# Context and small weights handed over transposed and in partition order, and fold scales from norms summed by TensorE, in a two-block attention and feed-forward kernel

## The chip, the cores and the metric

The kernel runs on one core of one Trainium2 chip. The metric is the device time of one execution in microseconds. Three timed runs of the kernel before gave 551.06, 551.45 and 552.51 us, median 551.45. The profile is of one further execution, which took 552.02 us; its span from the first to the last recorded instruction is 550.2 us, so 1.8 us lie around the span. The last digit of the times has no weight: the three runs lie 0.26% apart.

## The reference

The input `x` is [4, 1024, 256], the context is [4, 77, 256], everything in float32. Four residual blocks follow one another:

```python
x = x + _L0_xattn_ref(_layernorm(x), ctx_1024, mask_BxS2_bk0, Wq, bq, Wk, bk, Wv, bv, Wo, bo)   # one head, 256 wide
x = x + _L0_ffn_ref(_layernorm(x), W_r, W_k, W_v, mu_r, mu_k)      # mixes each token with the one before it
x = x + _L1_xattn_ref(_layernorm(x), ctx_1024, ctx_1024, mask, Wq, Wk, Wv, Wo)      # 16 heads of 64
x = x + _L1_ffn_ref(_layernorm(x), clip_x, clip_down, w_gate, w_up, w_down)         # fake-quantised, 704 wide
```

The first feed-forward block is `sigmoid(xr @ W_r.T) * (square(relu(xk @ W_k.T)) @ W_v.T)`, with `xr = mu_r * x + (1 - mu_r) * x_prev` and `xk` likewise. The 16-head attention has no biases; the quantised block rounds activations to integers with one scale for the whole tensor.

## The kernel before

The 4096 tokens are 32 tiles of 128. Up to `steps1` the kernel does the first two blocks, tile by tile in a software pipeline: `for s in range(-2, 35)` each engine runs its own `step(s)`, in which it works on tile s (attention of block 0), s+1 (its layer norm and scores), s-1 (second layer norm) and s-2 and s-3 (feed-forward). Every engine has its order written out by hand, and semaphores connect them. After that come `steps3` (16-head attention) and the quantised feed-forward.

Ahead of and among the first steps lies set-up work, in named units. A unit is filled by TensorE into a PSUM bank (`fill(name)`) and emptied by ScalarE or VectorE (`empty(name)`, ScalarE where `on_scalar` says so). There are three sorts. Transposes: TensorE multiplies a block with the identity, because `nc.tensor.matmul` contracts over the partitions; `ctx0`, `ctx1` turn the context, `vectors` turns ten rows of biases and mixing factors into columns, `weight_T` makes `Wq0`, `Wr`, `Wk`, `Wv` and the four `Wq1_k`. Products of block 0: `K0`, `K1`, `V0`, `V1`, then `G0`, `G1` (queries' weights times keys), `row` and `VW0` to `VW3`. Products of the 16-head block: `key0` to `key7` and `value0` to `value7`, one per pair of heads. The units in `EARLY` are filled before the first step, in the order `ctx0, ctx1, vectors, K0, K1, Wq0, V0, G0, G1, row`; the others in the steps -1 to 10.

From step 3 on, one of 32 folds a step (`fold_of`) turns keys and values into folded weights in two float16 parts, a high one by ScalarE (`high_parts`) and the rest by VectorE (`low_parts`). The first fold needs a power-of-two scale that keeps all of them inside float16. Before, VectorE takes largest absolute values: `weight_bounds` makes 16 reductions of 128x512, four for each of the weights Wk1, Wq1, Wv1 and Wo1, spread over the steps -2 to 2 by hand, and one over the context. In step 3 TensorE transposes the 17 columns, `largest_bounds` reduces them, TensorE spreads them to all partitions, and `fold_scales` makes eight dependent VectorE instructions of them, each waiting for the one before:

```python
if s == 3:
    pe.wait_ge(*emptied(unit_at["value2"]))
    pe.wait_ge(n0["bounds_found"], NB + 1)
    nc.tensor.transpose(banks[7][0:NB, 0:P], bounds, ident[:, :])
```

ScalarE's first `high_parts(1)` waits for the end of `fold_scales`. The loads of all inputs are issued by SyncE's queue in one order, without waits; ScalarE's queue issues the vectors, the mask and a bias. The weights come as `(c p) n -> p c n`, so each partition reads two runs.

In the rows, TensorE's matmuls of all kinds carry L1623, transposes of weights L1641, of the attention probabilities L1685 (one at the head of each step from 0 on: it marks the step), of the normalised tiles L1707 and L1714. L1271 is the VectorE instruction that adds the attention's result to the tile, once per step. L1101 is a bound, L1131 to L1133 are `largest_bounds`, L1146 to L1154 `fold_scales`, L859 the first high part, L830 ScalarE's evacuation of a transposed weight, L872 that of the transposed probabilities, L911 block 0's exponential, L1297 and L1304 the addition of the mask and the row maximum ahead of it, L699 GpSimd's power to -0.5.

## Time and profile before

| | |
|---|---|
| timed runs, median (lowest to highest) | 551.45 us (551.06 to 552.51) |
| profiled execution, its own time | 552.02 us |
| its span | 550.2 us |
| busy in the span: TensorE, weight load, VectorE | 494.8, 343.9, 466.5 us |
| busy in the span: ScalarE, GpSimd | 379.9, 346.1 us |
| TensorE clock granted, mean of the span | 0.975 |
| first two blocks (steps -2 to 34) | from the start to some 200 us |
| 16-head attention | some 200 to 454 us |
| quantised feed-forward | some 454 us to the end |

Busy times of one engine may be added; those of different engines lie beside one another. A busy TensorE is not one at its peak, since matmuls are pipelined and their ends are modelled. Times in rows count from the start of the span; "x16" after a row means that 16 instructions were merged into it. A float32 matmul shows as two records, so a transpose of a 256-wide tile (two blocks) is x2 and a product with two chunks x4. A row's idle time in brackets is what the engine waited before it, and the engine and line that released it.

### The profile page before, as it was taken

The numbers are of one execution on the slowest core, as the hardware profiler recorded it, in microseconds if no ns is written. First come the engines' busy times: TensorE is split into PE (matmuls) and PEld (weight loads), VectorE is DVE, ScalarE is ACT, GpSimd is POOL, SyncE is SP. The second block draws the span as 40 slices with busy tenths as digits, with TensorE's granted clock in tenths as the row PEclk, the third lists the DMA queues.
The fourth block names the chain that finished last, engine by engine and source line by source line (L and its number), as shares of the span: only waits on it lengthen the run. The fifth ranks groups of instructions, "written<-read, shape, count | busy, mean of one in ns | idle before, by whom it ended". The sixth has DMA issues, their size and how long they took to land. (4 is left out here: it accounts for less than half of the span.)

```text
span 550.2 us, 11176 instructions
## 1 busy us (share of the span) xinstructions
PE 494.8 (90%) x3192; PEld 343.9 (62%) x3192; DVE 466.5 (85%) x1364; ACT 379.9 (69%) x1058; POOL 346.1 (63%) x459
## 2 busy tenths in 40 slices
PE   6988999999999987998898999999999856998395
PEld 5776777778777763565565666666666543333283
DVE  2888888999999977889897989989989746999775
ACT  2353545555655656798897888888888715999490
POOL 1123544565555543879788988998989832999230
PEclk9999999999999998899999999999999996999789
DMA  7950012022042065555878675665666642341398
GB/s 254 353 182 2 14 27 40 1 40 40 2 77 39 8 191 106 106 113 116 156 159 137 114 116 106 116 118 113 117 114 116 93 87 56 79 97 39 127 328 281
DMA packets 153263, 60.25 MB, mean 110 GB/s; under 512 B 136021, under 2 KB 148979, under 8 KB 153203
## 3 DMA queue, kind: packets, MB, share of 16 engines
q1 hardware_dynamic: 149295, 50.46, 43.0%
q0 software_dynamic: 3600, 8.91, 4.7%
q8 instruction: 26, 0.43, 0.3%
q10 hardware_dynamic: 308, 0.18, 0.2%
q14 instruction: 34, 0.28, 0.2%
HBM read 13.00 MB, written 4.19 MB: 31 GB/s over the span
## 5 line engine op out<-in xcount | busy, mean ns | idle before, releaser
L1623 PE MATMUL bank<-arena,work 128*128 128x256 f16 (+2 forms) x1536 | 216.5, 299 | 17.7 <-DMA work<-work 16.2
L1623 PEld LDWEIGHTS bank<-arena,work 128*128 128x128 f16 x1536 | 147.3, 98 | 84.5 <-issue 14.5
L1623 PE MATMUL bank<-work 128*128 128x128 f32 (+3 forms) x704 | 124.2, 324 | 2.0 <-POOL work L691 2.0
L1623 PEld LDWEIGHTS bank<-work 128*128 128x128 f32 (+1 forms) x704 | 99.0, 191 | 10.1 <-POOL work L691 3.4
L723 POOL TENSOR_TENSOR work<-work,small 128x770 f32<-128x770 f32 (+1 forms) x63 | 76.2, 1230 | 17.8 <-ACT small L984 17.4
L732 POOL TENSOR_TENSOR work<-work 128x770 f16<-128x770 f32 (+1 forms) x62 | 82.8, 1357 | 6.3 <-ACT work L979 6.1
L959 ACT ACTIVATE work<-bank,small 128x77 f32<-128x77 f32 x160 | 64.1, 413 | 1.1
L1379 DVE TENSOR_REDUCE small<-bank 128x5 f32<-128x385 f32 (+1 forms) x96 | 55.3, 577 | 9.5 <-PE bank L1623 9.3
L1206 DVE BATCH_NORM_STATS2 small<-x_sb 128x6 f32<-128x256 f32 x128 | 51.1, 417 | 1.2 <-DMA x_sb<-in_x 0.5
L979 ACT ACTIVATE work<-work 128x770 f16<-128x770 f32 (+1 forms) x64 | 46.0, 719 | 2.2 <-DVE work L1419 1.4
L1389 DVE TENSOR_TENSOR work<-bank,small 128x385 f32<-128x385 f32 x64 | 38.3, 598 | 6.4
L715 POOL TENSOR_TENSOR x_sb<-x_sb,sdrow 128x256 f32<-128x256 f32 x32 | 23.3, 728 | 31.6 <-DVE sdrow L1266 31.6
L968 ACT ACTIVATE work<-work,small 128x385 f32<-128x385 f32 x64 | 41.5, 649 | 0.5 <-DVE work L1389 0.4
L1397 DVE TENSOR_REDUCE small<-work 128x5 f32<-128x385 f32 x64 | 37.7, 590 | 4.8 <-ACT work L968 2.8
L699 POOL TENSOR_TENSOR small<-small 128x2 f32<-128x2 f32 (+1 forms) x34 | 23.1, 681 | 29.4 <-DVE small L1310 26.5
L1246 DVE SCALAR_TENSOR_TENSOR work<-work,small 128x128 f32<-128x128 f32 x128 | 36.6, 347 | 2.0 <-POOL work L685 1.4
L750 POOL TENSOR_TENSOR small<-small 128x2 f32<-128x2 f32 (+1 forms) x37 | 24.8, 671 | 17.6 <-DVE small L1456 12.8
L1539 DVE TENSOR_REDUCE small<-arena 128x1 f32<-128x512 f32 x48 | 30.1, 676 | 2.3 <-POOL arena L791 2.3
L959 ACT ACTIVATION_READ_ACCUMULATOR work<-bank,small 128x1 f32 x160 | 32.0, 200 | 0.0
L1623 PE MATMUL bank<-work,wuT 128*128 128x512 bf16 x96 | 29.5, 390 | 2.6 <-DVE arena L1534 2.6
L1623 PE MATMUL bank<-wdT,work 128*128 128x256 bf16 x192 | 24.9, 293 | 7.6 <-DMA work<-work 5.5
L1623 PE MATMUL bank<-work,wgT 128*128 128x512 bf16 x96 | 29.8, 393 | 1.2 <-DMA work<-work 0.7
(182 smaller groups left out, 886.8 us busy)
## 6 DMA issues: line engine op xcount, KB each, us to landing
work<-work POOLq DMA_DIRECT2D x15, 384.0 KB, 4.0
out_x<-x_sb SPq DMA_DIRECT2D x7, 512.0 KB, 4.2
x_sb<-in_x SPq DMA_DIRECT2D x3, 1024.0 KB, 12.7
work<-work POOLq DMA_DIRECT2D x7, 256.0 KB, 2.3
work<-work SPq DMA_TRANSPOSE x105, 3.5
xn<-xn POOLq DMA_DIRECT2D x3, 384.0 KB, 3.1
arena<-in_L_xattn_Wk SPq DMA_DIRECT2D x1, 1024.0 KB, 10.7
arena<-in_L_xattn_Wq SPq DMA_DIRECT2D x1, 1024.0 KB, 13.2
```

What stands on the lines that cost most here:

```text
L723: nc.gpsimd.tensor_tensor(part, part, rec3s[:, h0:h0 + nh].unsqueeze(2).to_broadcast([P, nh, L]), ALU.mult).then_inc(n["probs3_ready"], 1)
L732: nc.gpsimd.tensor_tensor(P16[i % 2][:, 1, cols_], es[i % 2][:, cols_], P16[i % 2][:, 0, cols_], ALU.subtract).then_inc(n["P16_ready"], 1)
L959: last = nc.scalar.activation(es[s % 2][:, h * L:(h + 1) * L], banks[3 * (s % 2)][:, h * L:(h + 1) * L], ACT.Exp, scale=unscale[:, 0:1], b ...
L968: nc.scalar.activation(part, part, ACT.Exp, scale=unscale[:, 0:1]).then_inc(n["exp3_done"], 1)
L979: nc.scalar.activation(P16[i % 2][:, 0, cols_], es[i % 2][:, cols_], ACT.Copy).then_inc(n["P16_high"], 1)
L1206: v.bn_stats(st, tile(i)).then_inc(n[tag + "_stats"], 1)
L1246: last = v.scalar_tensor_tensor(dst[:, c, :], dx[:, c, :], mu[:, c:c + 1], xT2[:, c, 0:P], ALU.mult, ALU.add)
L1379: v.tensor_reduce(mx3[:, h0:h0 + nh] if q else nmx, banks[3 * (s % 2) + q][:, 0:nh * L] .rearrange("p (h k) -> p h k", h=nh), AX.X, ALU.ma ...
L1389: v.tensor_tensor(es[s % 2][:, h0 * L:(h0 + nh) * L].rearrange("p (h k) -> p h k", h=nh), banks[3 * (s % 2) + q][:, 0:nh * L].rearrange("p ...
L1397: v.tensor_reduce(sum3[:, h0:h0 + nh], es[s % 2][:, h0 * L:(h0 + nh) * L] .rearrange("p (h k) -> p h k", h=nh), AX.X, ALU.add).then_inc(n[ ...
L1539: v.tensor_reduce(hmxv[:, g, m:m + 1], hT[:, m, bass.ds(g * GW, GW)], AX.X, ALU.max, apply_absolute_value=True).then_inc(n["hmax_ready"], 1)
L1623: return nc.tensor.matmul(o_, l, r, start=start, stop=stop)
```

## The change

The kernel's arguments are laid out differently before they are handed over: the context, `Wq0`, `W_r`, `W_k`, `W_v` and `Wq1` come transposed, and these and the other small weights come in the order of the partitions, so that each partition's part is one run; five vectors come as one [128, 10] array. All the transposing units and their evacuations go; the loads go straight to where the transposed copies were. `W_v` still passes through ScalarE once, to be halved. On SyncE's queue the first two tiles of `x` move ahead of `Wq0`. `G0` and `G1` come ahead of `V0` in `EARLY`; the masks of VectorE come after its step -2.

The 17 absolute maxima go. ScalarE squares the context (one instruction) and the four weights (16 instructions of 128x512, each with its sum in a column of `sumsq`) in the steps -1 to 2; TensorE multiplies both by a matrix of ones in step 3; VectorE reduces (`largest_norms`), GpSimd takes the power -0.5 of five columns, and `fold_scales` has three VectorE instructions. TensorE's waits at the head of the steps 2 and 3 change accordingly.

```diff
-        rWq0 = raw(NC * D).rearrange("p (c n) -> p c n", c=NC)
-        rWr = raw(NC * D).rearrange("p (c n) -> p c n", c=NC)
-        rWk = raw(NC * D).rearrange("p (c n) -> p c n", c=NC)
         rWv = raw(NC * D).rearrange("p (c n) -> p c n", c=NC)
-        rWq1 = raw(NC * HD).rearrange("p (c n) -> p c n", c=NC)
-        rctx = raw(B * D).rearrange("p (b n) -> p b n", b=B)
+        squares = raw(NC * BL).rearrange("p (c k) -> p c k", c=NC)
+        unused = [raw(NC * HD // BQ, BF16) for _ in range(4 * BQ)]
...
-        for c in range(NC):
-            unit(f"ctx{c}", c, c == 0, ("ctx_loaded", 16), "copy",
-                 [(rctx[0:L, b, c * P:(c + 1) * P], L, ident[0:L, 0:L]) for b in range(B)], cT[:, c, :], P, 1.0)
-        unit("vectors", 2, False, ("vectors_loaded", 80), "copy", [(vector_rows, 5 * NC, ident[0:5 * NC, 0:5 * NC])],
-             small[:, 0:5 * NC], P, 1.0)
         for c in range(NC):
             unit(f"K{c}", 4 + c, True, ("w_key0_loaded", 16), "K", c)
-        weight_T("Wq0", 3, ("w_query0_loaded", 16), rWq0, WqT0, 1.0)
+        unit("G0", 7, False, ("w_query0_loaded", 16), "G", 0)
+        unit("G1", 1, False, None, "G", 1)
...
-        weight_T("Wr", 5, ("w_ffn0_loaded", 48), rWr, WrT, 1.0)
-        weight_T("Wk", 6, None, rWk, WkT, 1.0)
-        weight_T("Wv", 1, None, rWv, WvT, 0.5)
-        for p, bank in ((1, 7), (2, 2), (3, 7)):
+        for p, bank in ((1, 5), (2, 6), (3, 7)):
             key_unit(p, bank)
-        for k, bank in enumerate((2, 5, 6, 1)):
-            q = 2 * k
-            pieces = [(rWq1[:, c, (q + e) * P:(q + e + 1) * P], P, ident[:, :]) for e in range(2) for c in range(NC)]
-            unit(f"Wq1_{k}", bank, True, ("w_query1_loaded", 16) if k == 0 else None, "copy", pieces,
-                 WqT1[:, q:q + 2, :].rearrange("p q c -> p (q c)"), P, 1.0)
-        key_unit(4, 7)
-        for p, bank in enumerate((5, 7, 6)):
+        key_unit(4, 5)
+        for p, bank in enumerate((6, 5, 7)):
...
-        SCALE_STEPS, FOLD_SCALES = 12, 8
+        SCALE_STEPS, FOLD_SCALES = 10, 6
...
-            load(rctx[0:L, :, :], ctx_in.rearrange("b k n -> k b n"), n0["ctx_loaded"])
-            load(Wk0s, Wk0.rearrange(two, p=P), n0["w_key0_loaded"])
-            load(rWq0, Wq0.rearrange(two, p=P), n0["w_query0_loaded"])
+            load(cT, ctx_T, n0["ctx_loaded"])
+            load(Wk0s, Wk0, n0["w_key0_loaded"])
             load_x(0, 2, n0["x_head_loaded"])
-            load(Wv0s, Wv0.rearrange(two, p=P), n0["w_value_out0_loaded"])
-            load(Wo0s, Wo0.rearrange(two, p=P), n0["w_value_out0_loaded"])
-            load(Wk1s, Wk1.rearrange(two, p=P), n0["w_key1_loaded"])
+            load(WqT0, Wq0_T, n0["w_query0_loaded"])
+            load(Wv0s, Wv0, n0["w_value_out0_loaded"])
+            load(Wo0s, Wo0, n0["w_value_out0_loaded"])
+            load(Wk1s, Wk1, n0["w_key1_loaded"])
             s = n0["w_ffn0_loaded"]
-            load(rWr, W_r.rearrange(two, p=P), s)
-            load(rWk, W_k.rearrange(two, p=P), s)
-            load(rWv, W_v.rearrange(two, p=P), s)
+            load(WrT, W_r_T, s)
+            load(WkT, W_k_T, s)
+            load(rWv, W_v_T, s)
             load_x(2, TB, n0["x_first_loaded"])
-            load(rWq1, Wq1.rearrange(two, p=P), n0["w_query1_loaded"])
+            load(WqT1, Wq1_T, n0["w_query1_loaded"])
...
+                if s == 3:
+
+                    pool.wait_ge(n0["scale_steps"], 3)
+                    nc.gpsimd.tensor_tensor(inorm, norms, neghalf.to_broadcast([P, NORMS]), ALU.pow).then_inc(n0["norms_inverted"], 1)
...
-            for r, src in enumerate((mu_r, mu_k, bq0, bk0, bv0)):
-                load(vector_rows[r * NC:(r + 1) * NC, :], src.rearrange("(c p) -> c p", p=P), "vectors_loaded")
+            load(small[:, 0:5 * NC], vectors, "vectors_loaded")
...
+            act.wait_ge(n0["ctx_loaded"], 16)
+            nc.scalar.activation(squares, cT, ACT.Square, scale=1.0 / PAIR_TOP).then_inc(n0["ctx_squared"], 1)
+            for name in ("K0", "K1", "V0"):
                 empty(name)
+
+            def square(e, quarters):
+
+                name, w, scale = (("query1", WqT1, 1.0), ("value1", Wv1s, 1.0), ("key1", Wk1s, float(DH) ** -0.5), ("out1", Wo1s, 1.0))[e]
+                flat = w.rearrange("p a n -> p (a n)")
+                words = flat.shape[1] // BQ
+                act.wait_ge(n0[f"w_{name}_loaded"], 16)
+                for q in quarters:
+                    nc.scalar.activation(unused[e * BQ + q], flat[:, q * words:(q + 1) * words], ACT.Square, scale=scale,
+                                         accum_out=sumsq[:, e * BQ + q:e * BQ + q + 1]).then_inc(n0["weights_squared"], 1)
...
+                if s == -1:
+                    square(2, range(0, 2))
                 if s == 0:
-                    for name in ("Wr", "Wk", "Wv"):
-                        empty(name)
+                    act.wait_ge(n0["w_ffn0_loaded"], 48)
+                    nc.scalar.activation(WvT, rWv, ACT.Copy, scale=0.5).then_inc(n0["v_halved"], 1)
+                    square(2, range(2, BQ))
+                    square(0, range(0, 1))
...
                if s == 1:
-                    for k in range(NP // 2):
-                        empty(f"Wq1_{k}")
+                    square(0, range(1, BQ))
...
+                    square(1, range(0, BQ))
+                if s == 2:
+                    square(3, range(0, BQ))
...
+            def masks():
+
+                dve.wait_ge(n0["mask_bias_loaded"], 32)
+                v.tensor_copy(maskf, keep_u8).then_inc(ms, 1)
+                dve.wait_ge(ms, NC + 1)
+                v.tensor_scalar(mask16, maskf, float(D) ** -0.5, None, ALU.mult).then_inc(ms, 1)
+                v.tensor_scalar(maskneg, maskf, -1.0, -MASKED, ALU.add, ALU.mult).then_inc(ms, 1)
+
+            def largest_norms():
+
+                dve.wait_ge(n0["norms_shared"], 1)
+                v.tensor_reduce(norms[:, 0:4], banks[7][:, BL:BL + 4 * BQ].rearrange("p (e q) -> p e q", e=4), AX.X, ALU.add)\
+                    .then_inc(sc, 1)
+                v.tensor_reduce(norms[:, 4:5], banks[7][:, 0:BL], AX.X, ALU.max).then_inc(sc, 1)
+                dve.wait_ge(sc, 2)
+                v.tensor_scalar(norms, norms, TINY, None, ALU.max).then_inc(sc, 1)
...
-                dve.wait_ge(n0["bounds_shared"], 1)
-                shared = banks[7][:, 2 * P:2 * P + NB]
-                schain(v.tensor_reduce(boundsa[:, 0:4], shared[:, 0:4 * BQ].rearrange("p (e q) -> p e q", e=4), AX.X, ALU.max))
-                schain(v.tensor_copy(boundsa[:, 4:5], shared[:, 4 * BQ:NB]))
-                schain(v.tensor_tensor(btmp, boundsa[:, 0:2], boundsa[:, 2:4], ALU.mult))
-                schain(v.tensor_scalar(btmp, btmp, boundsa[:, 4:5], TINY, ALU.mult, ALU.max))
-                schain(v.reciprocal(scales, btmp))
-                schain(v.tensor_scalar(btmp[:, 0:1], scales[:, 0:1], PAIR_TOP * DH ** 0.5 / (DH * D), SCALE_TOP,
-                                       ALU.mult, ALU.min))
-                schain(v.tensor_scalar(btmp[:, 1:2], scales[:, 1:2], PAIR_TOP / (DH * D), SCALE_TOP, ALU.mult, ALU.min))
+                dve.wait_ge(n0["norms_inverted"], 1)
+                schain(v.tensor_tensor(btmp, inorm[:, 0:2], inorm[:, 2:4], ALU.mult))
+                schain(v.tensor_scalar(btmp, btmp, inorm[:, 4:5], SCALE_TOP, ALU.mult, ALU.min))
...
                     dve.wait_ge(*emptied(unit_at["row"]))
-                    weight_bounds(1, 2)
                 if s == 0:
-                    weight_bounds(3, 4)
                     empty("VW3")
-                    weight_bounds(4, 6)
-                if s == 1:
-                    weight_bounds(7, 10)
-                if s == 2:
-                    weight_bounds(11, 12)
...
+            steps1(step, {FIRST1: masks, NT - 1: first_norm3, NT + 1: second_norm3})
...
-                    pe.wait_ge(*emptied(unit_at["Wq1_3"]))
+                    pe.wait_ge(n0["w_ffn0_loaded"], 48)
+                    pe.wait_ge(n0["w_query1_loaded"], 16)
                 if s == 3:
+                    pe.wait_ge(n0["v_halved"], 1)
                     pe.wait_ge(*emptied(unit_at["value2"]))
-                    pe.wait_ge(n0["bounds_found"], NB + 1)
-                    nc.tensor.transpose(banks[7][0:NB, 0:P], bounds, ident[:, :]).then_inc(n0["bounds_transposed"], 1)
+                    pe.wait_ge(n0["ctx_squared"], 1)
+                    for c in range(NC):
+                        mm(banks[7][:, 0:BL], ones[:, :], squares[:, c, :], c == 0, c == NC - 1)
+                    pe.wait_ge(n0["weights_squared"], 4 * BQ)
+                    mm(banks[7][:, BL:BL + 4 * BQ], ones[:, :], sumsq, True, True).then_inc(n0["norms_shared"], 1)
...
-                    for name in ("VW3", "Wr", "Wk", "Wv"):
-                        fill(name)
-                if s == 1:
-                    for k in range(NP // 2):
-                        fill(f"Wq1_{k}")
+                    fill("VW3")
                 if s == 2:
                     fill("value2")
-                if s == 3:
-                    pe.wait_ge(n0["bounds_maxed"], 2)
-                    mm(banks[7][:, 2 * P:2 * P + NB], ones[0:NB, :], spread[0:NB, 0:NB], True, True).then_inc(n0["bounds_shared"], 1)
...
+def laid_out(np, inputs):
+
+    P_ = 128
+
+    def chunks(a):
+        rows, n = a.shape
+        return a.reshape(rows // P_, P_, n).transpose(1, 0, 2)
+
+    given = {k: np.asarray(v) for k, v in inputs.items()}
+    ctx = given["ctx_1024"]
+    vectors = np.stack([given[k] for k in ("L0_ffn_mu_r", "L0_ffn_mu_k", "L0_xattn_bq", "L0_xattn_bk", "L0_xattn_bv")])
+    laid = {"x": given["x"], "ctx_T": chunks(ctx.reshape(-1, ctx.shape[2]).T),
+            "keep_mask": given["mask_BxS2_bk0"], "add_mask": given["mask_Bx1x1xS2_ff0"],
+            "vectors": vectors.reshape(-1, P_).T, "Wq0_T": chunks(given["L0_xattn_Wq"].T)}
+    for name, key in (("Wk0", "L0_xattn_Wk"), ("Wv0", "L0_xattn_Wv"), ("Wo0", "L0_xattn_Wo")):
+        laid[name] = chunks(given[key])
+    laid["bo0"] = given["L0_xattn_bo"]
+    for name, key in (("W_r_T", "L0_ffn_W_r"), ("W_k_T", "L0_ffn_W_k"), ("W_v_T", "L0_ffn_W_v"), ("Wq1_T", "L1_xattn_Wq")):
+        laid[name] = chunks(given[key].T)
+    for name, key in (("Wk1", "L1_xattn_Wk"), ("Wv1", "L1_xattn_Wv"), ("Wo1", "L1_xattn_Wo")):
+        laid[name] = chunks(given[key])
+    for name in ("clip_x", "clip_down", "w_gate", "w_up", "w_down"):
+        laid[name] = given["L1_ffn_" + name]
+    return {k: np.ascontiguousarray(v) for k, v in laid.items()}
```

## Rows read from the trace of the kernel before

**Rows 1.** VectorE in order of time: start, duration, line, instruction; four steps' L1271.

```profile
22.72 0.48 DVE L1271 SCALAR_TENSOR_TENSOR x_sb<-bank,small,x_sb 128x256 f32<-128x256 f32 x1 [1.58 <-PE bank L1623]
...
44.70 0.47 DVE L1271 SCALAR_TENSOR_TENSOR x_sb<-bank,small,x_sb 128x256 f32<-128x256 f32 x1
...
53.30 0.47 DVE L1271 SCALAR_TENSOR_TENSOR x_sb<-bank,small,x_sb 128x256 f32<-128x256 f32 x1
...
59.15 0.48 DVE L1271 SCALAR_TENSOR_TENSOR x_sb<-bank,small,x_sb 128x256 f32<-128x256 f32 x1
```

**Rows 2.** Step 3: us; busy PE, PEld, DVE, ACT, POOL; clock, DMA, GB/s.

```profile
42.00:51.00 9.00, 6.85 (x38) 4.89 (x38) 7.26 (x31) 2.85 (x9) 2.83 (x5) 1.00 0.01 3
```

**Rows 3.** TensorE in order of time, steps up to 3.

```profile
11.91 1.30 PE L1623 MATMUL bank<-work,arena 128*128 128x308 f32 x4 [1.55 <-DMA arena<-in_L_xattn_Wo]
13.05 3.27 PE L1623 MATMUL bank<-arena 128*128 128x308 f32 x12
16.16 0.38 PE L1714 MATMUL bank<-ident,work 128*128 128x128 f32 x2
...
21.08 0.27 PE L1685 MATMUL bank<-ident,work 128*77 128x128 f32 x1
...
23.60 1.47 PE L1641 MATMUL bank<-ident,arena 128*128 128x128 f32 x12
...
27.43 0.27 PE L1685 MATMUL bank<-ident,work 128*77 128x128 f32 x1
...
29.45 1.91 PE L1641 MATMUL bank<-ident,arena 128*128 128x128 f32 x16
...
33.72 0.27 PE L1685 MATMUL bank<-ident,work 128*77 128x128 f32 x1
...
41.84 0.27 PE L1681 MATMUL bank<-ident,small 128*17 128x128 f32 x1 [1.98 <-DVE small L1101]
```

**Rows 4.** ScalarE in order of time, steps 1 and 2.

```profile
30.20 2.08 ACT L830 ACTIVATE arena<-bank 128x512 f32<-128x512 f32 x4
...
34.25 0.26 ACT L872 ACTIVATE work<-bank 77x128 f32<-77x128 f32 x1
...
38.87 0.36 ACT L911 ACTIVATE work<-work,small 128x77 f32<-128x77 f32 x1 [0.62 <-DVE small L1304]
```

**Rows 5.** ScalarE by line and shape, whole span: count, busy us, mean ns.

```profile
L979 ACT ACTIVATE work<-work 128x462 f16<-128x462 f32 x32 | 18.8, 588 | 1.4 <-DVE work L1419 1.4
...
L821 ACT ACT_TABLE_LOAD x1 | 1.3, 1283 | 3.4 <-issue 3.4
```

**Rows 6.** ScalarE in order of time, accumulating exponentials of the 16-head block.

```profile
302.19 0.41 ACT L959 ACTIVATE work<-bank,small 128x77 f32<-128x77 f32 x1
302.49 0.20 ACT L959 ACTIVATION_READ_ACCUMULATOR work<-bank,small 128x1 f32 x1
302.58 0.41 ACT L959 ACTIVATE work<-bank,small 128x77 f32<-128x77 f32 x1
```

**Rows 7.** VectorE in order of time: the last bounds, then `fold_scales`.

```profile
39.25 2.45 DVE L1101 TENSOR_REDUCE small<-xn 128x1 f32<-128x512 f32 x4
...
45.29 0.18 DVE L1146 TENSOR_REDUCE small<-bank 128x4 f32<-128x16 f32 x1
...
45.89 0.52 DVE L1149 TENSOR_SCALAR small<-small 128x2 f32<-128x2 f32 x1
...
47.02 0.17 DVE L1154 TENSOR_SCALAR small<-small 128x2 int32<-128x2 int32 x1
```

**Rows 8.** Issue of the load of `Wq1` by SyncE's queue.

```profile
8.97 3.45 SPq L532 DMA_DIRECT2D arena<-in_L_xattn_Wq  x1
```

**Rows 9.** Transfers: bytes and us from issue to landing, load of `Wq1`.

```profile
arena<-in_L_xattn_Wq SPq DMA_DIRECT2D x1, 1024.0 KB, 13.2
```

**Rows 10.** GpSimd by line and shape, first 60 us.

```profile
L699 POOL TENSOR_TENSOR small<-small 128x2 f32<-128x2 f32 x5 | 3.5, 697 | 10.0 <-DVE small L1310 9.8
...
L699 POOL TENSOR_TENSOR small<-small 128x1 f32<-128x1 f32 x2 | 1.1, 560 | 15.6 <-DVE small L1310 15.6
```

108 lines of the change are left out of this document (22 added, 86 removed).

## The prediction

> **What bounds the kernel now.** I read the table by engine first: TensorE is busy for 494.8 of 550.2 us and VectorE for 466.5, so no single engine explains the start, where the change lies. The chain of waits is of no help here, since it is followed back only to 433.80 us, in the 16-head attention. So I read the instructions in order of time, engine by engine, with the start of L1271 as the clock of the steps. It starts at 22.72 in step 0 and at 44.70, 53.30 and 59.15 in the steps 3, 4 and 5 [rows 1]. From step 5 on a step takes some 6 us; step 4 came 8.6 us after step 3, and the first tile's transposes only at 16.16 [rows 3]. The reader is to see four places in the rows. Before the first tile TensorE waits 1.55 us for Wo0, and then does V0, G0, G1 and `row` [rows 3]. In steps 0 and 1 it runs without a gap, and 12 and 16 transposes of weights lie in that [rows 3]. At the head of step 3 it waits 1.98 us for VectorE's last bounds, which end at 41.7 [rows 3, 7]. Then `fold_scales` runs from 45.29 to 47.19 [rows 7], and ScalarE's first high part waits for it. No later instruction waits for an absolute time: in step 3 the transfers are down to a share of 0.01 [rows 2], so the loads have landed, and everything behind follows from step to step. So what is gained until the first high part is gained at the end, as long as no step in between takes it back. I work out the new times of the step heads on the clock of this trace.
>
> **The first tile.** V0 starts at 11.91, when Wo0 has landed; its product and the three of G0, G1 and `row` (12 records, 3.27 us, 1.04 from one unit to the next) precede the tile's transposes at 16.16 [rows 3]. Now G0 and G1 stand ahead of V0. TensorE was idle for 1.55 us before V0 and no longer transposes the context, the vectors and Wq0, so G0 and G1 (2.1 us) fit ahead of 11.9 if Wq0 has landed by 9.8. Behind Wo0 stay V0 (1.14) and `row` (1.04): 11.91 + 2.18 = 14.1. The gain is 2.05 us. Bounds: 1.0 if the load of Wq0, now behind the two tiles of x on the queue, holds G0 back by 1 us; 3.6 if Wo0 is there 1.55 us earlier. I take no earlier landing. The masks that move behind VectorE's first step end before G0 is evacuated, in VectorE's idle time; the five small vector loads that become one free ScalarE's queue and are on no path.
>
> How the transfers are spread could alter that. The rows show only that V0 waited for Wo0. The Trainium skill (DMA: Bandwidth & Descriptors, "Why a DMA increments its semaphore by 16 and not by 1") says that a transfer is split over the largest number up to 16 that divides its outer size, so 77 rows of context would use 11 engines, and the new 128 use 16; by that rule Wo0 would land some tenths sooner. No row here shows single engines.
>
> **Step 0.** From 16.16 to the head of step 0 at 21.08 TensorE is busy with V1, scores, VW0, VW1 and key0, none of which changes: 4.92 us, so 19.0. ScalarE's two new squares (1.2 us) delay the exponential of tile 0 to some 17.9, hidden behind those products; without that cover they would cost up to 1.2.
>
> **A square.** Nothing in the trace is a square with its sum. L979 reads SBUF and takes 588 ns for 462 columns [rows 5], so 512 take some 0.63 us. With the sum, the accumulating exponentials start 0.39 apart at 0.41 of their own [rows 6], so I take 0.61 per square. Bounds: 0.52, as the evacuations of 512 columns of Wq1 (2.08 for four [rows 4]), and 0.83, if the 0.20 of the accumulator's reading [rows 6] comes on top of 0.63. The nearest row is the accumulating one, hence 0.61.
>
> **Step 1.** The head was 6.35 us after step 0's. The transposes go: 16 take 1.91 and 12 take 1.47 [rows 3], 0.11 for each, so 12 are worth 1.3. 19.03 + 5.05 = 24.1. ScalarE now has the halving of W_v (0.52) and three squares (1.83) where it had three evacuations, and its exponential of tile 1 ends near 24.1 as well: a tie. The load of Wq1 is needed there at 23.0 and landed at 8.97 + 13.2 = 22.2 [rows 8, 9]; free for 0.8 us.
>
> **Step 2.** The head was 6.29 us later; 16 transposes less are 1.76. But TensorE then waits for ScalarE's copy of the tile, which those transposes covered: ScalarE began its evacuations at 30.20, 0.75 after TensorE began on them [rows 3, 4]; I take 0.65 of it. 24.1 + 4.53 + 0.65 = 29.3. Here ScalarE becomes the bound. Its squares begin 3.35 earlier than the 30.20, at 26.85; three end at 28.7, the exponential and key4 at 29.5, value0 (filled at 29.3) at 29.7, and four squares more at 32.1. Queued behind them is the copy of the transposed probabilities of tile 2, which was at 34.25 [rows 4] and is now at 32.1: the gain shrinks from 4.4 to 2.15. TensorE's attention product and VectorE's addition wait for that copy.
>
> **Step 3.** From that copy to the exponential at 38.87 were 4.62 us [rows 4]; 0.35 of that was TensorE still at value1, now long done (bounds 0 and 0.6). So 36.4, its own 0.35, and the last four squares (2.44): 39.2. TensorE waits for the 16th square at the head of step 3, all of tile 3's work queued behind; its product with the ones comes at 39.3 where the bounds' transpose was at 41.84 [rows 3], gain 2.5. The context's product (four records) lies in the wait before it. `largest_norms` has a reduction over 308 columns that `largest_bounds` had not: between 0.18 for 16 columns and 0.61 for 512 (four in 2.45 us [rows 7]), I take 0.45. Gain 2.1.
>
> **The scale.** Eight dependent instructions took 1.90 us. Three remain: 0.20, the one with a column as operand (L1149 took 0.52, the next began 0.55 later), and 0.17: 0.92 [rows 7]. That saves 1.0; 1.3 if that slow form is not slow on this operand. GpSimd's power is 560 ns on one column and 697 on two [rows 10], so some 1.1 on five; it lies beside VectorE's 2.5 us of mixing, normalising and adding, on an engine that is busy for 2.83 of 9.00 us [rows 2]. GpSimd's copy of tile 2's carried column is queued behind it and is due no earlier. If the power took more than 2.5 us, the excess would be on the path. The clock needs no term: it is granted in full in step 3 with TensorE busy for 6.85 of 9.00 us [rows 2], and the new gap before step 3 is some 2.5 us against 1.98.
>
> **The sum.** 2.15 at tile 2's copy, + 0.35 for value1, less 0.05 of rounding at the ones, less 0.45 for the reduction, + 1.0 for the scale, makes 3.0 to 3.1; I take 3.1. The profiled execution of 552.02 would take 548.9. The median of the three runs is 0.57 below it, so 548.4. VectorE's 16 bounds at 0.61 come to nothing by themselves: they move to ScalarE as 16 squares at 0.61.
>
> **The rivals.**
> (a) The transfers arrive sooner, with runs of 2 and 8 KB instead of 1 and 4. For it: TensorE's wait of 1.55 for Wo0 [rows 3] can go. Against it: the last weights ride on a full queue, and Wq1 is then due at 21.5, before 22.2. Gain 3.1 + 1.55, less up to 0.7: about 547.
> (b) The squares take more, or the start is held back by Wq0. Fourteen squares lie on the path (three in the tie of step 0, seven in step 1, four in step 2), so at 0.83 each they cost 3.1 more and the gain is 0: 551.4. With G0 1 us late alone the gain is 2.1 or less: 549.4. Against it: rows 6.
> (c) Slower: a square needs another activation table than the exponential and the hyperbolic tangent. The trace has a load of 1.283 us at L821 [rows 5] and Exp, Tanh, Relu and Copy of steps -2 to 34 run on it. The three groups of squares in the steps 1 and 2 would need six loads, 7.7 us, against a gain of 3.1: 556.0. It decides from three switches on. Against it: four functions already share a table. The Trainium skill (ScalarE: Activation LUTs, "Table sets: the hidden batching unit") says that the cheap functions are in every set, without naming the square in that list, and puts a switch at some 2.66 us; by that price the case would give 564.
>
> **How the numbers follow.** Forecast 0.56, its own range 547.3 to 549.8 (gain 1.65 to 4.15, from the terms' bounds without their extremes); (a) 0.14; (b) 0.24; (c) 0.06. 0.3% of 551.45 is 1.65 us, about what a measurement of this kernel can tell from no change. Faster is the forecast and (a), 0.70. Of (b), 0.22 lies within 0.3%, and 0.02 is slower with (c): 0.08. The range of 8 in 10 reaches to (a) with part of the extra and nearly through (b): 546.5 to 551.2.
>
> **What would show it.** In the profile of the changed kernel: no L1641-like transposes; the first tile's transposes near 14.1, the heads of the steps 0, 1, 2 near 19.0, 24.1, 29.3; squares 0.61 apart on ScalarE; tile 2's probabilities copied right behind four squares near 32; TensorE waiting for ScalarE near 37 to 39.3; L1271 of the steps 3, 4 and 5 near 42.6, 50.2 and 56.1, and from there the old distances. A second table load before 400 us, squares of 0.8, or a step 2 head later than 31 would make the forecast wrong; a Wo0 at 10.5 would make it too high.

## The result and the profile after

The changed kernel took 546.03 us in the median of its first four runs (544.84 to 547.89), the kernel before 551.98 (551.06 to 554.02). The ratio is 0.989, its 95% interval 0.986 to 0.992: about 6 us less, where 3.1 were forecast, and below the range. Repeated in one series with other kernels it had 546.60 us against 552.35, 5.75 us less. The profiled execution took 545.82 us, its span is 544.0.

The first blocks went almost as worked out. VectorE in order of time, kernel after (start, duration, line, instruction); L1237 is the L1271 of [rows 1], L1104 the new reduction of `largest_norms`, L1118 to L1120 the new `fold_scales`:

```profile
20.36 0.48 DVE L1237 SCALAR_TENSOR_TENSOR x_sb<-bank,small,x_sb 128x256 f32<-128x256 f32 x1 [1.25 <-PE bank L1573]
...
41.56 0.47 DVE L1104 TENSOR_REDUCE small<-bank 128x1 f32<-128x308 f32 x1
...
44.25 0.48 DVE L1237 SCALAR_TENSOR_TENSOR x_sb<-bank,small,x_sb 128x256 f32<-128x256 f32 x1
44.64 0.51 DVE L1118 TENSOR_TENSOR small<-small 128x2 f32<-128x2 f32 x1
45.19 0.23 DVE L1119 TENSOR_SCALAR small<-small 128x2 f32<-128x2 f32 x1
45.45 0.51 DVE L1120 TENSOR_SCALAR small<-small 128x2 int32<-128x2 int32 x1
...
51.69 0.47 DVE L1237 SCALAR_TENSOR_TENSOR x_sb<-bank,small,x_sb 128x256 f32<-128x256 f32 x1
...
57.54 0.48 DVE L1237 SCALAR_TENSOR_TENSOR x_sb<-bank,small,x_sb 128x256 f32<-128x256 f32 x1
```

TensorE in order of time, kernel after. These rows answer [rows 3]: the first tile's transposes (L1663), the heads of the steps 0, 1 and 2 (L1634), the wait for tile 2's copy, the 16 products of k, and the product with the ones in the place of the bounds' transpose:

```profile
13.81 0.38 PE L1663 MATMUL bank<-ident,work 128*128 128x128 f32 x2
...
18.72 0.27 PE L1634 MATMUL bank<-ident,work 128*77 128x128 f32 x1
...
23.77 0.28 PE L1634 MATMUL bank<-ident,work 128*77 128x128 f32 x1
...
29.07 0.30 PE L1634 MATMUL bank<-ident,work 128*77 128x128 f32 x1
...
32.34 0.70 PE L1573 MATMUL bank<-work 77*128 77x256 f32 x2 [1.85 <-ACT work L859]
...
34.81 3.55 PE L1573 MATMUL bank<-work 128*128 128x128 f32 x16
...
41.04 0.39 PE L1573 MATMUL bank<-small,ones 128*128 128x16 f32 x2 [0.73 <-ACT arena L830]
```

ScalarE in order of time, kernel after: the last of four squares (L830) with its sum, and the copy of tile 2's probabilities behind it (that of [rows 4] at 34.25):

```profile
31.41 0.61 ACT L830 ACTIVATE arena<-xn 128x512 bf16<-128x512 f32 x1
31.93 0.19 ACT L830 ACTIVATION_READ_ACCUMULATOR arena<-xn 128x1 f32 x1
32.02 0.26 ACT L859 ACTIVATE work<-bank 77x128 f32<-77x128 f32 x1
```

All starts up to that copy are within 0.35 us of the forecast. Then the steps 3 to 5 come 1.4 to 1.7 us behind it, because TensorE ran at half clock for a while: the same 16 products took 3.55 us here and 2.37 in the repeat below. Here are two stretches of the kernel after (us; busy PE, PEld, DVE, ACT, POOL; granted clock, DMA share, GB/s), and step 3 in the manner of [rows 2]:

```profile
34.00:38.00 4.00, 4.00 (x18) 3.55 (x17) 0.64 (x5) 0.98 (x3) 1.22 (x2) 0.59 0.02 6
38.00:44.00 6.00, 4.53 (x21) 2.57 (x19) 3.04 (x14) 3.44 (x12) 2.05 (x3) 1.00 0.00 0
...
42.00:51.00 9.00, 7.25 (x40) 5.06 (x38) 8.05 (x33) 3.66 (x11) 4.09 (x7) 1.00 0.00 0
```

So in this profile the first five steps gave only 59.15 - 57.54 = 1.61 us [rows 1], and yet the span is 6.2 us shorter. More than half of the gain lies behind the last line that the change touched, much of it hundreds of microseconds behind. One such place is the down-projection. The chain of waits of the kernel before (start, us, what). The first piece is the wait for the last transposing transfer of the 16-head attention, the second that for the quantised activations that the transfers of L806 widen for the down-projection:

```profile
445.70 4.67 DMA work<-work
...
518.28 4.65 DMA work<-work
```

The chain of the kernel after has this in the place of the second piece, and TensorE's work in the place of the first:

```profile
513.57 2.57 DMA work<-work
```

VectorE's first and fifth scaled product of the down-projection (L1604 before, L1554 after; each row here merges up to four of the 32) are 6.86 us apart before and 3.31 after, but after, a later gap is wider, 4.96 us between the rows at 520.73 and 525.69:

```profile
519.29 1.42 DVE L1604 TENSOR_TENSOR work<-bank,sdrow 128x256 f32<-128x256 f32 x4 [1.05 <-PE bank L1623]
...
526.15 1.09 DVE L1604 TENSOR_TENSOR work<-bank,sdrow 128x256 f32<-128x256 f32 x3 [4.25 <-PE bank L1623]
```

```profile
514.72 1.66 DVE L1554 TENSOR_TENSOR work<-bank,sdrow 128x256 f32<-128x256 f32 x4 [1.19 <-PE bank L1573]
...
518.03 1.42 DVE L1554 TENSOR_TENSOR work<-bank,sdrow 128x256 f32<-128x256 f32 x4 [0.45 <-PE bank L1573]
520.73 1.42 DVE L1554 TENSOR_TENSOR work<-bank,sdrow 128x256 f32<-128x256 f32 x4
525.69 1.42 DVE L1554 TENSOR_TENSOR work<-bank,sdrow 128x256 f32<-128x256 f32 x4 [2.35 <-PE bank L1573]
```

The other place is the end of the 16-head attention: its last two additions (L1430 before, L1380 after) are 5.85 us apart before and 4.03 after. From the last addition to the end the two profiles take 98.8 and 97.7 us. The two places together make 3.0 of the 6.2 us, the steps up to 5 make 1.6, and the rest lies in between.

### The profile page after: what moved, and what is told of

It is laid out like the page before. It is cut to its first block and busy times, and to the rows that moved or that the text cites. A ratio compares the mean times of both kernels' runs of the same rounds, so it can differ in the third digit from the quotient of the medians.

```text
span 544.0 us, 11095 instructions
## 1 busy us (share of the span) xinstructions
PE 491.2 (90%) x3154; PEld 340.4 (63%) x3154; DVE 455.2 (84%) x1340; ACT 386.3 (71%) x1083; POOL 347.5 (64%) x460
## 5 line engine op out<-in xcount | busy, mean ns | idle before, releaser
L1573 PEld LDWEIGHTS bank<-work 128*128 128x128 f32 (+1 forms) x704 | 100.3, 194 | 13.3 <-POOL work L667 3.4
L952 ACT ACTIVATION_READ_ACCUMULATOR work<-bank,small 128x1 f32 x160 | 32.1, 201 | 0.0
L661 POOL TENSOR_TENSOR work<-work 128x256 f32<-128x256 f32 x32 | 19.6, 612 | 17.5 <-ACT work L884 17.5
```

What stands on the lines that cost most here:

```text
L952: last = nc.scalar.activation(es[s % 2][:, h * L:(h + 1) * L], banks[3 * (s % 2)][:, h * L:(h + 1) * L], ACT.Exp, scale=unscale[:, 0:1], b ...
L1573: return nc.tensor.matmul(o_, l, r, start=start, stop=stop)
```

## The experiments

Two questions: is the step working right (first series), and what made the gain behind the first blocks (second and third series)? Each series has its own runs of the kernel before on the same chip.

### First series: the parts of the change (kernel before: 552.35 us)

**after_again and before_again** are the two kernels once more, for the scatter of profiles.

> The changed kernel once more. Theory S (the steps' terms): the first two blocks end 1.6 us sooner than before where the TensorE clock falls in step 2, as in its first profile, and some 3.1 where it does not; the other 4.5 us that its first profile showed behind step 34 come from where the clock's half stretches fall and are not the change's, so that with more rounds its gain comes out at 3 to 5 us. Theory L (later): something that the change shifted, such as the columns of the small tile, makes the 16-head attention itself 2 us shorter in every execution; then the gain stays at 6 and the attention's distance from first to last L1430 is again near 211.0 against 213.5.

> The kernel before against itself: ratio 1.000 within 0.3%. Its second profile says how far the sections of one program wander: theory S expects the transition and the attention to differ from the first profile by 1 us or more each with the first two blocks equal within 0.1; theory L expects 213.5 us again for the attention (within 0.3) and half stretches of the clock in the same places.

Measured: 546.60 us, ratio 0.9895 (0.9867 to 0.9923), and 553.22 us, ratio 1.0007 (0.9989 to 1.0025). Neither theory held as it was written. The gain stayed near 6 us, where S had 3 to 5. L wanted a shorter attention in every execution, but from its first to its last addition it takes 220.0 and 218.9 us in the two profiles of before, 217.5 and 218.9 in those of after. In the repeat of after no half clock fell into the first steps: the addition of step 5 comes at 56.18, a gain of 2.97 against [rows 1], where 3.1 had been worked out. In the repeat of before a half clock did, and the steps are 2.41 us late; the lines behind TensorE's two waits show it, 4.01 us for the 12 records that took 3.27 in [rows 3]:

```profile
12.63 2.30 PE L1623 MATMUL bank<-work,arena 128*128 128x308 f32 x4 [1.81 <-DMA arena<-in_L_xattn_Wo]
14.73 4.01 PE L1623 MATMUL bank<-arena 128*128 128x308 f32 x12
```

The long waits came back in it: 4.53 us at 447.41 and 4.08 at 520.13 on the chain, the additions 5.67 apart, the scaled products 5.91. From the last addition to the end the repeats take 98.7 and 97.7.

**layout_only** has the new layouts, and the old bounds on VectorE (16 reductions, transpose, eight steps of `fold_scales`) instead of the squares.

```diff
@@ ScalarE
-                    square(1, range(0, BQ))
-                if s == 2:
-                    square(3, range(0, BQ))
...
@@ VectorE
+                v.tensor_reduce(bounds[0:w.shape[0], at_:at_ + 1], w, AX.X, ALU.max, apply_absolute_value=True).then_inc(bf, 1)
```

> The changed layout and order, but the scales from VectorE's 17 largest absolute values as before; no squares. Theory S: ScalarE's squares are what holds step 2 back, so without them the copy of tile 2's probabilities comes near 29.6 instead of 32.0, the last bound ends near 36.6, and L1271 of step 4 is 4.5 to 5 us sooner than before: this one beats the changed kernel by 1.5 to 3 us. Rival N (the norms bring the gain): VectorE's bounds hold the steps back as before, step 4 is at most 2.3 us sooner than before, and it is slower than the changed kernel by 1 us or more.

Measured: 549.55 us, ratio 0.9935 (0.9909 to 0.9961). I had it beat the whole change; it is 3 us slower. VectorE's first bound now waits for Wk1, with the normalising of the first tile behind it, and at the head of step 3 TensorE waits as in [rows 3], only sooner. VectorE, then TensorE, of layout_only:

```profile
13.29 0.69 DVE L1076 TENSOR_REDUCE small<-arena 128x1 f32<-128x512 f32 x1 [3.04 <-DMA arena<-in_Wk]
```

```profile
40.33 0.27 PE L1654 MATMUL bank<-ident,small 128*17 128x128 f32 x1 [1.98 <-DVE small L1076]
```

By the medians all but the bounds gives 2.8 us of the 5.75, and moving them off VectorE the other 3, though the two intervals overlap a little. Of the 2.8, only 1.2 are there by step 5 of its profile, at 57.96 (a half clock lies from 41.3 to 48.2); the rest lies far behind, as with the whole change.

**squares_spread** moves the squares of the last two groups (Wv1 and Wo1) into ScalarE's pauses of step 2. In the kernel after, those of Wv1 stand ahead of tile 2's copy and those of Wo1 at the end of the step.

```diff
@@ ScalarE, step(s)
                     empty("value1")
+                    square(1, range(0, 2))
...
                 if s == 2:
+                    square(1, range(2, BQ))
                     empty("value2")
+                    square(3, range(0, 1))
...
                     nc.scalar.activation(kr, banks[1][:, 0:D], ACT.Relu).then_inc(n["relu_ready"], 1)
+                if s == 2:
+                    square(3, range(1, 2))
...
                     empty("value0")
-                    square(1, range(0, BQ))
                 if s == 2:
-                    square(3, range(0, BQ))
+                    square(3, range(2, BQ))
```

> The changed kernel with the eight squares of Wv1 and Wo1 moved into ScalarE's waits of step 2: two behind value1, two ahead of value2, one behind it, one behind the relu, two behind the exponential. Theory S: tile 2's probabilities are copied near 29.5, the 16th square ends near 37 instead of 40.8, step 4 is 5 to 6 us sooner than before (3 to 4 sooner than in the changed kernel), whose time it beats by about as much. Rival: TensorE or VectorE is late next, and less than 1 us of that is left at step 5.

Measured: 544.07 us (543.74 to 545.23), ratio 0.9849 (0.9826 to 0.9871), better than both kernels. Tile 2's copy goes out at 29.64 and the addition of step 5 comes at 53.92, 2.26 us ahead of after_again. ScalarE of squares_spread:

```profile
29.64 0.26 ACT L859 ACTIVATE work<-bank 77x128 f32<-77x128 f32 x1
```

### Second series: fetches, clock, squares (kernel before: 551.59 us)

What could reach from the first steps to 518 us? The trace has one thing that depends on how many instructions came before: the queue named q8, of the kind "instruction", brings packets of 16 KB, 26 of them in the kernel before, 25 in the kernel after, which has 38 matmul records and 38 weight loads less. I take them for TensorE's instructions: it has 6384 records before, one packet for some 250, and no other engine has more than a quarter of that. Transfers in the 6 us around the wait of 4.65 us (kernel before, 517 to 523 us), by queue (packets, MB, share), then issues and us to landing:

```profile
q0 software_dynamic: 665, 1.85, 89.0%
q8 instruction: 1, 0.02, 1.0%
...
work<-work POOLq DMA_DIRECT2D x4, 384.0 KB, 5.3
```

The same of the kernel after (512 to 518 us), without a q8 packet:

```profile
q0 software_dynamic: 647, 1.79, 85.5%
...
work<-work POOLq DMA_DIRECT2D x4, 384.0 KB, 3.3
```

The single packets of the trace have that one start at 520.6 and take 0.96 us on one of the 16 DMA engines, where a 3 KB packet of the widening takes 0.14. At 447.8, inside the wait of 4.67 us, another takes 1.18 us, among 256-byte packets of 0.02. Behind it the transfer's last packets trickle, from 448.9 to 449.7 in this row of the kernel before (GB/s in 40 slices of 445 to 451 us):

```profile
GB/s 208 207 112 9 119 203 213 113 7 0 0 0 26 195 225 212 210 200 323 175 31 0 0 0 0 0 7 7 9 12 9 2 0 0 0 0 0 0 0 0
```

**after_padded**: 38 more transposes at the start, so that TensorE's stream is as long as before.

```diff
-            for _ in range(WARM):
+            for _ in range(8):
                 nc.tensor.transpose(banks[7][:, 0:P], ident[:, :], ident[:, :])
+            for _ in range(WARM - 8 + 38):
+                nc.tensor.transpose(banks[7][0:1, 0:P], ident[:, 0:1], ident[:, :])
```

> The changed kernel with 38 more small transposes (one column each) among TensorE's opening ones, so that TensorE's instruction stream is again as long before each point as in the kernel before: the change had taken out 38 matmul records and as many weight loads. Theory (the gain behind the first blocks comes from where TensorE's 16 KB instruction fetches fall): 1.8 us at the last attention tile and 1.5 to 2 us in the down-projection come back; the gain against the kernel before falls from 5.8 to about 3, the ratio to about 0.995, and a fetch lies again inside the last transposing transfer (landing over 4 us behind its issue). Rival (something else of the change, not the length of the stream): ratio as after_again, 0.9895, and the last attention tile 1.8 us early as there.

Measured: 552.57 us, ratio 1.0017 (0.9994 to 1.0039): the whole gain is gone, more than I said. A one-column float32 transpose takes 0.13 us, as 46 of them last 6.06 us, so the start itself is later and a half clock falls in behind it: step 5 at 60.83, 4.65 after after_again. That alone would take most of the gain, so the median does not test the fetches. The profile does: behind step 5 nothing is gained either. From there to the end it takes 491.6 us, as the kernel before (491.1), where after_again takes 488.9. Both waits are back, 4.40 us at 448.20 and 4.74 at 520.57, with packets of q8 at 450.3 and 522.1.

**after_filled** and **before_filled** test the clock: spare transposes in TensorE's waits, 14 behind tile 2's scores and 12 ahead of V0.

```diff
@@ after_filled, s == 2, behind value1
+                    pe.wait_ge(*emptied(unit_at["key3"]))
+                    for _ in range(14):
+                        nc.tensor.transpose(banks[7][:, 0:P], ident[:, :], ident[:, :])
@@ before_filled, ahead of V0
+                    for _ in range(12):
+                        nc.tensor.transpose(banks[6][:, 0:P], ident[:, :], ident[:, :])
```

> The changed kernel with 14 spare 128x128 transposes behind tile 2's scores, where TensorE stood 1.85 us waiting for ScalarE's copy. Theory (the halved clock at 33.9 to 37.3 us came of that pause and makes the wide spread of the times): no stretch at half clock before the first high part, VectorE's addition of the fifth step near 56.2 in every profile, a median 0.5 to 1 us under after_again's 546.6 and a narrower spread. Rival (the halved clock falls by chance, whatever TensorE does there): median and spread as after_again.

> The kernel before with 12 spare 128x128 transposes ahead of V0, in TensorE's wait for Wo0. Theory (that wait, and the one for Wq, halve the clock at 12.8 to 16.2 us in part of the executions, 2.4 us when it falls): no such stretch, median about 1 us under the kernel before, ratio 0.998, narrower spread. Rival: no difference of the clock, ratio 1.000. V0 starts at 11.9 with either, as Wo0 lands then.

Measured: 546.51 us (544.0 to 548.41), ratio 0.9908 (0.9877 to 0.994), and 550.61 us, ratio 0.998 (0.9953 to 1.0006). The filled kernel after is no faster than after_again and scatters as widely, so the half clock of the first steps isn't what spreads the times. before_filled came out as I said, but it doesn't show what I said: its profile has a half clock from 52 to 55 us all the same, and its 12 pairs moved the fetches, too. In the table below it stands with the others by where its fetches fall.

**squares_short** takes each square over 16 of 512 columns; most of the norm sums are left out.

```diff
-  nc.scalar.activation(unused[e * BQ + q], flat[:, q * words:(q + 1) * words], ACT.Square, ...
+  nc.scalar.activation(unused[e * BQ + q][:, 0:16], flat[:, q * words:q * words + 16], ACT.Square, ...
```

> The changed kernel with each of the 16 squares taken over 16 of its 512 columns: it leaves out most of the norm sums, so its output is not the reference's. Theory (the squares stand in front of tile 2's copy of the probabilities on ScalarE and hold TensorE): a square falls from 0.62 to about 0.2 us, the copy of tile 2's probabilities starts near 29.6 in place of 32.0, TensorE's pause of 1.85 us goes, the fifth step's addition comes at 54 or sooner (56.2 in after_again), ratio near 0.985. Rival (the squares are free, the step waits for the tiles anyhow): the fifth step's addition stays near 56.2 and the ratio at 0.9895.

Measured: 542.25 us, ratio 0.9853 (0.9818 to 0.9888); tile 2's copy at 30.39, step 5 at 53.27, 2.91 sooner than after_again. The squares are on the path and cost 2.9 us of it; squares_spread had hidden 2.3 of these with all the sums made. Against layout_only, where VectorE makes bounds instead, the squares still win by 3 us.

### Third series: moving the fetches alone (kernel before: 551.41 us)

**before_shift38 and before_shift64** give the kernel before more work: 38 or 64 spare transposes in a wait of TensorE.

```diff
@@ kernel before, TensorE, step3(s)
+                    if s == 1:
+                        for _ in range(38):       # 64 in the other
+                            nc.tensor.transpose(attn3[0:1, 0:P // 2].bitcast(BF16), identb[:, 0:1], identb[:, :])
                     pe.wait_ge(*landed("xT3_ready", s))
```

> The kernel before with 38 spare one-column bf16 transposes in TensorE's 3.30 us wait ahead of the second tile of the second attention (at 218 us): work that the wait should cover, and 38 more pairs of instructions before every later point. Theory (where TensorE's 16 KB instruction fetches fall costs or gives microseconds): the fetches at 447.8 and 520.6 us come some 38 pairs earlier in the program and leave the two last transfers of the attention and of the down-projection; the last attention tile comes up to 1.8 us and the down-projection's widened tiles about 3.5 us sooner, the kernel with MORE work is 2 to 4 us faster, ratio 0.993 to 0.996. Rival (the fetches don't matter): ratio 1.000, or above by what of the transposes isn't covered.

> As before_shift38, with 64 spare transposes. Fetch theory: the fetches lie 64 pairs earlier in the program, again outside the two transfers: also 2 to 4 us faster than the kernel before, less about 1 us that the wait of 3.3 us doesn't cover. Rival: ratio 1.000 to 1.002.

Measured: 549.26 us, ratio 0.9961 (0.9939 to 0.9984), and 550.40 us, ratio 0.9985 (0.9962 to 1.0009). The kernel with 38 useless transposes is faster than without. With 64 it is not clearly so: the median is 1.0 us below, the interval holds 1, and the 2 to 4 us less 1 that I expected of it aren't there, although in its profile (548.62, its lowest time of twelve) both waits are gone. The two pieces of its chain that answer to those shown of before:

```profile
445.58 2.90 DMA work<-work
...
516.72 2.57 DMA work<-work
```

**after_late** gives the kernel after 38 spare transposes between attention and feed-forward part, at 450 us.

```diff
+            for _ in range(38):
+                nc.tensor.transpose(banks[7][0:1, 0:P // 2].bitcast(BF16), identb[:, 0:1], identb[:, :])
             share_max(n["xmax_spread"], n["xmax_steps"])
```

> The changed kernel with 38 spare one-column bf16 transposes in TensorE's 3.9 us wait between the second attention and the feed-forward part (at 446 to 450 us), so that the program is as long as before from there on, and as short as after until there. Fetch theory: the 1.8 us at the last attention tile stay, the gain in the down-projection (a jump of 3.5, net 1.5 to 2 us) goes, the fetch falls again inside the late transfer near 516; ratio about 0.993 where after_again had 0.9895. Rival: as after_again, 0.9895.

Measured: 548.29 us, ratio 0.9930 (0.9904 to 0.9957), the number expected; but its interval overlaps that of after_again. Its chain waits again at the down-projection, where a packet of q8 starts at 517.5, and the last two additions of the attention stay 4.03 apart:

```profile
515.88 4.03 DMA work<-work
```

And yet the place where the fetch was put back isn't where the profile is longer. From the last addition to the end it takes 97.3 us, where after and after_again take 97.7; its span is 1.7 longer than that of after_again, and 1.5 of these lie in the attention's last tile but one, under a half clock (0.51 granted from 440.6 to 444.1). So that its ratio met the expectation is in part luck.

The fourteen profiles side by side. Columns: start of a packet of q8 inside the last transposing transfer and inside the second of the widening transfers, the one at 518.28 before ("none": no packet in that transfer); the last two additions of the attention apart; first to fifth scaled product of the down-projection; us from the last addition to the end, and from the addition of step 5 to the end.

| kernel | q8 inside the two | attention | down | last addition to end | step 5 to end |
|---|---|---|---|---|---|
| before | 447.8 / 520.6 | 5.85 | 6.86 | 98.8 | 491.1 |
| before_again | 449.5 / 521.9 | 5.67 | 5.91 | 98.7 | 490.1 |
| after_padded | 450.3 / 522.1 | 5.33 | 6.91 | 98.8 | 491.6 |
| before_filled | 448.5 / none (519.8, ahead of it) | 5.13 | 3.45 | 96.7 | 488.7 |
| after_late | none / 517.5 | 4.03 | 5.11 | 97.3 | 490.7 |
| before_shift38 | none (442.6, ahead of it) / none | 4.92 | 3.31 | 97.1 | 488.1 |
| before_shift64 | none / none | 4.07 | 3.60 | 96.7 | 487.8 |
| after, after_again, after_filled | none / none | 4.03 | 3.30 to 3.36 | 97.7 to 97.8 | 486.5 to 489.1 |
| layout_only, squares_spread | none / none | 4.03 | 3.32, 3.54 | 97.3, 96.4 | 489.6, 489.0 |
| spread_v_first, squares_short | none / none | 4.03 | 3.31, 3.42 | 97.6, 97.1 | 485.8, 486.4 |

The scaled products are 5.1 us or more apart in the four profiles with a packet inside that transfer, and 3.6 or less in the ten others. The last additions are over 5.1 apart in the four with a packet inside the last transposing transfer. The transfers themselves part the same way. The widening one takes 4.03 to 4.74 us with a packet and 2.55 to 2.64 without, the transposing one 3.95 to 4.67 with and 2.90 to 2.93 without.

"None" doesn't mean that the down-projection is free of fetches. In the kernel after, one starts at 520.8, inside the next widening transfers (issued from 518.03 on), which take 5.62, 5.10 and 5.87 us; in before_shift38, with the same stores beside them and no packet until 533.4, they take 3.55, 3.05 and 3.88. Views of after, 518 to 524 us:

```profile
q8 instruction: 1, 0.02, 1.0%
issues: line engine op xcount, KB each, median us to landing
out_x<-x_sb SPq DMA_DIRECT2D x3, 512.0 KB, 5.1
work<-work POOLq DMA_DIRECT2D x4, 384.0 KB, 5.5
```

The clock has a part as well. Where the scaled products are 5.91 to 6.91 apart, TensorE went to half clock in that wait or right behind it (522.3 to 525.7 before, 0.50 granted; 524.8 to 528.2 in before_again); in after_late it did not, and there they are 5.11 apart.

**spread_v_first** is squares_spread with V0 ahead of G0 and G1.

```diff
+        unit("V0", 6, True, ("w_value_out0_loaded", 32), "V", 0)
         unit("G0", 7, False, ("w_query0_loaded", 16), "G", 0)
         unit("G1", 1, False, None, "G", 1)
-        unit("V0", 6, True, ("w_value_out0_loaded", 32), "V", 0)
```

> The kernel with the squares spread over ScalarE's pauses (ratio 0.9849) with V0 besides ahead of G0 and G1 among TensorE's first units. V0's weights land at 11.7 us, G0's transposed Wq at 9.6: if the first tile's chain goes by G and the score, V0 ahead holds G0 back by about 2 us and the kernel is slower by that (ratio 0.988); if it goes by V0 and VW0, a gain of up to 1 us (ratio 0.983). I take the first at 0.6.

Measured: 544.54 us, ratio 0.9884 (0.9850 to 0.9919), against its own runs of before. Its additions of the first steps come 2.9 us after those of squares_spread in the profile, part of it under a half clock (0.57 granted between 12 and 16 us). So V0 ahead of G0 doesn't help, and squares_spread stays the best version of these.

## Why the prediction was wrong

Right, by its own steps (times of after, or where a half clock lay in between, of after_again):

- **The first tile.** Forecast 14.1, measured 13.81. Wo0 was there a little before 11.91, and Wq0 landed in time for G0 and G1. Rival (a), transfers much sooner, did not come: V0 began at 11.73.
- **Steps 0 to 2.** Heads forecast at 19.0, 24.1, 29.3, measured at 18.72, 23.77, 29.07; the tie and the 0.65 for the bare copy held.
- **A square.** Forecast 0.61, measured 0.61 from one start to the next, with 0.62 and 0.19 for its two records: they overlap as the exponentials in [rows 6]. Rival (b) falls. There is one table load before 400 us, 1.283 us, as in [rows 5], so rival (c) falls too. The Trainium skill (ScalarE: Activation LUTs, "Table sets: the hidden batching unit") has the cheap functions in every set; by that rule, for the square as well, the trace agrees.
- **Tile 2's copy.** Forecast 32.1, measured 32.02.
- **The last bound and the scale.** The reduction over 308 columns was 0.45, measured 0.47. `fold_scales` was 0.92 and took 45.96 - 44.64 = 1.32: L1118 and L1120, over two columns, take 0.51 each, not 0.20 and 0.17, and L1119, with a column as operand, 0.23, not 0.52. That is a miss of 0.4 within the sum; GpSimd's power over five columns took 1.34 and stayed hidden.
- **The sum.** 3.1 forecast for step 5, 2.97 measured in the repeat. With the 0.4 missed, that it comes so near is partly luck. In the repeat the addition of step 4 follows that of step 3 after 7.45 us, 8.60 before: 1.15 gained there, though `fold_scales` gave 0.6 of it and not 1.0. The rest is not accounted for.

Two steps failed.

**"So what is gained until the first high part is gained at the end", resting on "No later instruction waits for an absolute time".** The words are true of the loads, and I took them to mean that everything behind is only shifted. It isn't: the removed instructions change where in the program the fetches of TensorE's own instructions fall. In the kernel before two of them fell into transfers for which the whole chain waited. That this can move the time is shown by before_shift38, which moves the fetches alone and gains 0.39% or 2.15 us by the medians, net of 0.5 to 0.8 us that the pause did not cover (step 5 to the attention's first addition: 173.1 us, in the two profiles of before 172.3 and 172.5); before_shift64, the same test once more, gives 1.0 us, not clear of noise. How much each place gives is read from the profiles, of which there are two of the kernel before and two of the kernel after. The last two additions of the attention come 1.8 and 1.6 us closer, and from the last addition to the end it takes 1.2 and 1.0 less. With 3.0 for the steps that makes 5.6 to 6.0, and 5.75 was measured.

This sum is an account and no proof. The stretches in between differ by more from profile to profile, and in the repeated pair they eat the attention's share. The down-projection gains so little because the fetch only moves on: its first five products gain 3.5 us, and then the fetch at 520.8 slows the next transfers, so that from the fifth product to the end after takes 26.0 us and before 24.1. The page of the profile shows the queue; I had read its line as negligible, since it has 0.3% of the DMA time.

The Trainium skill (Runtime: NRT & Kernel Launch, "Instruction fetch mechanics") says that the instructions are refilled in 16 KiB blocks of 256, and that crossing a block is "mostly hidden". The block size agrees with the packets of q8. Hidden the fetches were not in the places that were looked at: the two transfers above landed 1.0 to 2.2 us later with one inside. What the other fetches cost was not looked at one by one.

**"The clock needs no term."** In step 3 it was full, as forecast. I had looked there and not one step ahead: TensorE's new pause of 1.85 us in step 2 was followed by a half clock (0.59 granted between 34 and 38 us) in one of two profiles, which cost 1.4 us up to step 5. Filling the pause (after_filled) moved no median, so its worth over many executions is not shown to be anything.

**Open.** What the attention between its first and its 28th tile takes differs from profile to profile by up to 3.8 us (192.2 to 196.0), with no order by kernel; the ranges of the times, 3 to 5 us wide, are of that size. The last tile but one takes 4.8 to 5.1 us in nine profiles and 6.1 to 6.5 in five, and exactly these five (after_late, after_filled, layout_only, squares_spread, squares_short) have a half clock of 3.4 us in it; why the clock falls there in some and not in others I don't know. That a packet of 1 us delays a transfer by up to 2.2 us was seen, not taken apart.

## What to carry to other kernels

When a change removes or adds instructions on a busy engine, its later instruction fetches move too: look up which transfers the chain waits for, and whether a packet of the instruction queue lies inside one, before and after. Where an edit gives far more or less than its own place accounts for, pad the stream by as many instructions in an idle place and measure again, before you credit the edit. Compare the stretches of the profiles too, and do it with more than one padding: here one of two showed an effect clear of noise, and the padding at the very start (after_padded) cost time itself. And work that moves to another engine should go behind that engine's next copy for which TensorE waits: the sixteen squares cost 2.9 us in the order of the kernel after and some 0.6 with the last eight in ScalarE's pauses (2.9 less the 2.3 that squares_spread gained).

## What the chip showed that I had not expected

A fetch of TensorE's instructions is one packet of 16 KB that took 0.9 to 1.8 us in the fourteen traces; the wait for the widening transfer around it grew from 2.6 to between 4.0 and 4.7 us. The Trainium skill (DMA: Bandwidth & Descriptors, "Queues, rings and completion order") says that an engine changes between its queues packet by packet, which is what would put a large packet in front of small ones; which engine carried it, these rows don't show, nor whether the others had finished. A transposing product of one column and float32 took 0.13 us, one in bfloat16 0.06 (37 in 2.23 us), so a one-column transpose is no cheap filler.

The small VectorE operations of `fold_scales` have no fixed price by their form. The product of two pairs of columns took 0.16 us in before and 0.49 in layout_only, the one with a column as operand 0.52 and 0.23, and the bitwise operation on two columns 0.17 in both but 0.51 in after; before and layout_only have the same eight instructions. What decides it no run tested.
